# The place of VectorE's layer 1 sums in the last tile of a DLRM tower with a compressed interaction network

**Trace summary.** The page is one execution under the profiler, slowest core; times in us unless marked ns, Lnnn a source line. Parts: engine busy times, 40 slices in busy tenths (PEclk is TensorE's granted clock), DMA queues, the critical chain, the costliest instruction groups (busy, mean ns, idle before and its releaser), DMA issues.

```text
span 165.5 us, 3240 instructions
## 1 busy us (share of the span) xinstructions
PE 143.4 (87%) x1222; PEld 133.6 (81%) x1222; DVE 101.0 (61%) x326; ACT 83.7 (51%) x182; POOL 98.4 (59%) x106
## 2 busy tenths in 40 slices
PE   0699899914999999969999998999997099999994
PEld 0246799904999998959999997999997099999993
DVE  6856889996999998599308749900961880000030
ACT  3235889963266913863671545676506114661012
POOL 3777778777777787777777777777776000004000
PEclk9999999996599999999999999999999758999999
DMA  5959100001001211000112110012211000012000
GB/s 84 385 164 241 49 14 16 12 12 20 12 12 30 54 33 41 12 12 17 25 39 53 36 22 12 16 23 50 46 41 16 2 4 0 2 34 63 13 0 0
DMA packets 10726, 7.11 MB, mean 43 GB/s; under 512 B 5044, under 2 KB 10014, under 8 KB 10582
## 3 DMA queue, kind: packets, MB, share of 16 engines
q1 hardware_dynamic: 6982, 5.21, 11.4%
q0 software_dynamic: 3168, 1.66, 5.6%
q10 hardware_dynamic: 560, 0.03, 0.2%
HBM read 5.16 MB, written 0.00 MB: 31 GB/s over the span
## 4 chain that ended last, share of the span: by engine, by line
POOL 57%; issue 18%; PE 11%; SPq 5%; DMA 4%; DVE 2%; ACT 1%
POOL E L347 57%; PE bank L837 4%; PE bank L894 3%; SPq L325 3%; SPq L276 3%; DMA CB<-CB 2%; DMA E<-in_tbl_dram,idx 1%; DMA idx<-in_ids_dram 1%; DVE PT L489 1%; PE bank L855 1%; PE bank L902 1%; PE bank L871 1%; PE bank L882 1%; PE bank L885 1%; DVE BD L447 0%
## 5 line engine op out<-in xcount | busy, mean ns | idle before, releaser
L347 POOL DMA_INDIRECT E<-in_tbl_dram,idx x95 | 95.3, 1003 | 30.4 <-issue 28.6
L837 PE MATMUL bank<-BD,PT 128*105 128x104 f32 x512 | 51.9, 265 | 3.5 <-DVE BD L447 1.8
L837 PEld LDWEIGHTS bank<-BD,PT 128*105 128x105 f32 x512 | 51.0, 181 | 4.5 <-issue 4.5
L489 DVE TENSOR_TENSOR PT<-PT 128x32 f32<-128x32 f32 (+5 forms) x96 | 33.1, 377 | 1.6
L682 ACT COPY CA<-bank 105x416 f32<-105x416 f32 x32 | 16.2, 505 | 16.9 <-PE bank L837 16.9
L682 ACT COPY CB<-bank 105x416 f32<-105x416 f32 x32 | 16.2, 507 | 7.3 <-PE bank L837 7.0
L528 DVE TENSOR_TENSOR late<-bank,hd 128x128 f32<-128x128 f32 x16 | 4.2, 283 | 23.9 <-PE bank L885 23.9
L667 ACT COPY BD<-PT 32x128 f32<-32x128 f32 (+2 forms) x40 | 16.4, 411 | 4.4 <-DVE PT L441 4.0
L441 DVE STREAM_TRANSPOSE PT<-E 128x416 f32<-128x416 f32 (+3 forms) x16 | 9.0, 564 | 10.5 <-DMA E<-in_tbl_dram,idx 10.4
L894 PE MATMUL bank<-late,wt 128*128 128x128 f32 x64 | 9.9, 318 | 5.2 <-DVE late L532 5.1
L646 ACT COPY late<-bank 128x354 f32<-128x354 f32 (+1 forms) x27 | 12.4, 482 | 3.7 <-PE bank L778 2.6
(11 more groups left out here) (88 smaller groups left out, 167.5 us busy)
## 6 DMA issues: line engine op xcount, KB each, us to landing
CA<-in_L_rec_W_dram SPq DMA_DIRECT2D x1, 1664.0 KB, 7.4
E<-in_tbl_dram,idx POOLq DMA_INDIRECT x95, 2.4
wt<-in_W_top_dram SPq DMA_DIRECT2D x2, 512.0 KB
G<-CA SPq DMA_DIRECT2D x20, 32.5 KB
CB<-in_tbl_dram SPq DMA_DIRECT2D x3, 125.0 KB
ws<-in_L_rec_W_dram SPq DMA_DIRECT2D x1, 338.0 KB, 7.6
CA<-CA SPq DMA_DIRECT2D x4, 40.0 KB
CB<-CB SPq DMA_DIRECT2D x4, 40.0 KB
```

What stands on the lines that cost most here:

```text
L347: pool.indirect_dma_start(out=E[:, t, f, :], out_offset=None, in_=x[f"tbl_{f}"][:, :], in_offset=bass.IndirectOffsetOnAxis(ap=idx[:, t, f: ...
L489: last = nc.vector.tensor_tensor(PT[:, :, base + off(n):base + off(n) + n], e[:, :, 0:n], e[:, :, n:n + 1].to_broadcast([P, NG, n]), ALU.mult)
L837: last = nc.tensor.matmul(to, PT[:, g, lo:lo + m], BD[t % 2][:, g, :].rearrange("p (q j) -> p q j", q=Q), start=True, stop=True)
```

**Starting point.**

| | before |
|---|---|
| time, median of 3 runs | 168.58 us (168.03 to 168.69) |
| the profiled execution's own time | 167.32 us |
| its span | 165.5 us |
| TensorE busy, matmuls | 143.4 us (87%) |
| VectorE busy | 101.0 us (61%) |
| ScalarE busy | 83.7 us (51%) |
| GpSimd busy | 98.4 us (59%) |

**Computes.**

```python
def _cin_layer(x_prev, x0, W, b):
    return jnp.einsum('bik,bjk,hij->bhk', x_prev, x0, W) + b[None, :, None]
x1 = _cin_layer(inputs, inputs, W1, b1)      # inputs: 512 x 26 x 32, gathered
x2 = _cin_layer(x1, inputs, W2, b2)
z = jnp.sum(jnp.concatenate([x1, x2], axis=1), axis=-1)      # 512 x 256
h = jnp.concatenate([z, dense_ctx], axis=1)                  # 512 x 272
h = jnp.maximum(h @ W_top1 + b_top1, 0.0)                    # 272 x 512
h = jnp.maximum(h @ W_top2 + b_top2, 0.0)                    # 512 x 256
y = h @ W_top3                                               # 256 x 1
```

**Change tried.** In tile 3 VectorE's list held: transposes of part 2, transposes and BD copies of part 3, products of part 1, layer 1 sums of tile 2, products of parts 2 and 3. It now holds: transposes of part 2, products of part 1, layer 1 sums of tile 2, transposes and BD copies of part 3, products of parts 2 and 3. The same instructions run; tiles 0, 1 and 2 keep their order.

```diff
@@ def pairs(t):
                 fields(t, 2)
                 if t == 0:
                     found(1)
-                if t == 2:
+                if t >= 2:
                     products(t, 1, 2)
                     l1_out(t - 1)
                 fields(t, 3)
-                if t == 3:
-                    products(t, 1, 2)
-                if t in (1, 3):
+                if t == 1:
                     l1_out(t - 1)
-                if t == 1:
                     products(t, 1, 2)
                 products(t, 2, 4)
```

**After the run.** Run time went down by 3.6%.

The kernel after takes 162.55 us (median of 4 runs, 162.45 to 163.59), the kernel before 168.63 us in the same comparison (168.03 to 169.43): a ratio of 0.9641, 95% interval 0.9588 to 0.9695, or 6.1 us less.

What follows compares the result with a forecast made beforehand. Gathers on GpSimd pace the kernel to about 126 us, then one chain through VectorE, TensorE, DMA moves and final sums; moments 4.72 us earlier plus 0.7 from their matmuls gave -5.4: 168.58 to 163.2 us, range 162.4 to 165.2.

Steps and rivals of the forecast that it cites:

- Tile 2's spacing laid on tile 3: Tile 3, after part 2 transposes: layer 2 starts 2.85 us later, BD copies end 4.95 later, moments start 5.05 later.
- 4.72 us: Tile 3's moments on TensorE start at 131.12 us instead of 135.84, so 4.72 us earlier.
- The clock stays up in the shorter gap: TensorE ahead of layer 2: gap shrinks from 4.68 to 1.3 us, clock expected at 2.4 GHz; if it drops, 165.5 us.
- The first 16 moment matmuls: TensorE, tile 3: these take 1.70 us instead of 2.41, giving 0.7 us more.
- The copies into BD, ended later, were to fall under layer 2: VectorE, tile 3: BD copies finish about 1.3 us later than before, a cost hidden under layer 2.
- All behind the moments shifts along: ScalarE's copies, the DMA moves of moments and the final sums follow the moments and shift with them.
- The way to a slower time: Layer 1's results reach VectorE late, so moments start later by the 1.3 us moved ahead: 169.9 us; slower given 0.02.

**Why the prediction was right.**

**The main cause.** Before, layer 2 of tile 2 on TensorE, and behind it tile 3's moments, stood behind VectorE's list: a wait of 2.12 us for the last gather, the last transposes and BD copies, and products, none of which layer 2 needs. With the sums ahead of the last gather's pieces, layer 2 starts 2.75 us after VectorE's part 2 transposes instead of 6.22, and TensorE's idle stretch of 1.70 us, for 4.68, leaves its clock at 2.4 GHz. The sums moved alone gave the whole gain (162.57 us against 162.55 for the full change); the products moved alone gave 165.61 us. In the traces 5.78 us are gone between the part 2 transposes and the end: 3.47 us by the earlier start of layer 2, 1.54 us between that start and the moments (3.55 to 2.01), 0.71 us in the first 16 moment matmuls, 0.06 behind them. The middle two, 2.25 us, are what the clock gave back, less some 0.1 us for which the copies into BD now hold the moments.

**Tile 2's spacing laid on tile 3: right, a little short.** The change gives tile 3 the order that VectorE already has in tile 2, so the prediction took over the times of tile 2: layer 2 at 2.85 us and the moments at 5.05 us after the part 2 transposes. Measured were 2.75 and 4.76. The term "4.72 us" for the earlier start of the moments was 5.01. The 0.29 us are in VectorE's list: in tile 2 the BD copies ended 4.95 us after these transposes, here 4.66.

**The clock stays up in the shorter gap: right.** The gap was put at 1.3 us and was 1.70, and the granted clock was 1.00 in it and in layer 2. Before, it had fallen to 0.50 by 131 us, in the idle stretch, and came back between 137 and 138 us. Two kernels more bear on it: with the products alone moved the gap was 3.52 us, and the clock fell to 1.2 GHz as layer 2 began; with 18 matmuls whose result nobody reads put into the gap of the unchanged order, 1.80 us of idle time were left and it stayed. That last kernel gives the price by itself: 2.45 us less from the last transposes to the end, and a ratio of 0.9905 (0.9857 to 0.9954), although its last gather landed later. It is not one profile alone: over 32 executions of the kernel before the mean granted clock was 0.948 to 0.969, over five of the kernel after 0.968 to 0.979. The Trainium skill, "TensorE: Matmul & The Clock Gate", Part 1, says that a gate passes full or half of the clock pulses by how busy the array has been; the levels 1.00 and 0.50 in the granted clock agree. Its section Terms puts the penalty near the throttled time times one half: counting only the time in which TensorE had work, from 132.29 to about 137.4 by windows of 1 us, that is an estimate by that page of 2.6 us. Measured here were 2.25 and 2.45 us. Counted from where the clock fell, at about 130.6, the same rule would give an estimate of 3.4 us, more than was measured, as TensorE stood idle for the first 1.7 us of it.

**The first 16 moment matmuls: right.** 0.7 us was forecast from tile 2, and 0.71 was measured.

**The copies into BD, ended later, were to fall under layer 2: missed by some 0.1 us.** The copies ended at 132.61 and layer 2's row at 132.74, but the moments do not wait for the end of that row. With 18 extra matmuls in the gap of the unchanged order, and with 12 in that of the products alone moved, the copies were long done, and the moments began 1.89 and 1.88 us after layer 2 began, before its row ended. After the change they began 2.01 us after it, and 0.10 us after the copies. The same 0.10 us stands with the sums alone moved (130.73 and 130.83), with the sums also ahead of the products (131.40 and 131.50) and in tile 2 of the kernel before (102.11 and 102.21). So the copies, not layer 2, release the moments once the sums stand ahead of them. The forecast did not suffer, as tile 2's 5.05 us held this wait already. Moving the sums further forward is therefore worth little unless the copies move too: with the sums also ahead of the products, the moments waited until 5.39 us after the part 2 transposes.

**All behind the moments shifts along: right.** ScalarE's copies, the DMA moves and the final sums took 28.89 us from the first moments after, 29.66 before; of the 0.77 us between, 0.71 is in those 16 matmuls.

**The way to a slower time did not come.** It needed layer 1 to be late for VectorE. TensorE ended layer 1 at 129.00, and VectorE reached the sums at 130.01.

**The size.** The forecast was -5.4 us, the traces show -5.78 and the medians -6.1 (interval 5.1 to 6.9). Why the medians differ by more than the traces stays open: of the kernel before only one execution was profiled, and at 167.32 us it was faster than the median. In that profile the last gather's transposes came 2.54 us after those of part 2, and a later landing would go straight to the end. In four other kernels, three of them with such extra matmuls in the gap, they came 3.36 to 4.14 us after. But there a packet of instructions met the gather, and in the profile before none did. After the change one met it too: the last of the gather's sixteen completion updates came at 131.44, and VectorE reached the transposes at 131.47, 3.52 us after those of part 2. So the delay was hidden, though only just.

**What to carry to other kernels.**

An engine that works through a list in order passes its waits on to whoever waits for a later item: put what another engine needs now ahead of an item that waits for data still on its way, and let the work fill that wait. Price an idle stretch of TensorE by the idle time and by what the matmuls behind it take at the clock they are granted; a few matmuls whose result nobody reads, put into the gap, show the second part by itself, if the other waits are compared too, as here such matmuls also went with a later landing of a gather. When a stage hangs on two results, look which one is done last before moving the other further forward.

**What the runs showed of the hardware.**

- The landing of one small indirect DMA varies: from the start of its issue to VectorE's transposes, which waited for it, the last gather took 2.3 us in the kernel before (126.29 to 128.61) and 3.2 us with the products alone moved (125.57 to 128.78); with 38, 18 and 12 extra matmuls on TensorE it took 4.1, 3.8 and 3.8 us.
- Where it was late, a DMA packet of instructions (8 or 16 KB, 0.4 to 1.4 us long) ran at the same time. In each of the four late traces 14 or 15 of the gather's 16 completion updates came within 2.5 us of the start of the issue, as all 16 did before, and the last 3.2 to 4.1 us after it. The last part of the gather started as the packet ended: 129.59 against 129.61 with 18 extra matmuls, 130.27 against 130.29 with 38. That the two shared one DMA engine is argued from these times.
- In the kernel before, the last gather's first data packet started 1.66 us after the start of the issue (127.95), its last packet ended at 128.30, and the completion updates came from 128.31 to 128.58. The Trainium skill, "DMA: Bandwidth & Descriptors", section "Anatomy of one DMA — SWDGE (gpsimd) path", puts most of a small DMA's fixed cost of about 2 us in waiting for the write to be confirmed. Here most of the time had passed before the first data packet.
- An fp32 matmul of 128x128 by 128 columns counts as two instructions and took 0.23 us in a row of them at 2.4 GHz (4.18 us for 18, 2.84 us for 12).
- Idle stretches of TensorE of 1.00, 1.70, 1.78 and 1.80 us left the granted clock at 1.00; behind stretches of 3.52 and 4.68 us layer 2 ran at 0.50 in the profiled executions.
